# The order of the first gathers: records 1 and 2 ahead of nodes 0 and 1

## What was changed

Before the loop, GpSimd issued records 0, nodes 0, records 1, nodes 1, records 2, records 3. It now issues records 0, records 1, nodes 0, records 2, nodes 1, records 3. The same eighteen gathers are issued with the same waits for landed records and staged indices. The loop behind it is not touched.

```diff
             pool.addr_align(256, max_nops=8)
-            pool.wait_ge(staged, 1)
-            gather_rec(0)
-            pool.wait_ge(rec_in[0], 16 * GT)
-            gather_node(0)
-            pool.wait_ge(staged, 2)
-            gather_rec(1)
-            pool.wait_ge(rec_in[1], 16 * GT)
-            gather_node(1)
-            for q in range(2, RING):
+            for q in range(2):
                 pool.wait_ge(staged, q + 1)
                 gather_rec(q)
+            for q in range(2):
+                pool.wait_ge(rec_in[q], 16 * GT)
+                gather_node(q)
+                pool.wait_ge(staged, q + 3)
+                gather_rec(q + 2)
             with pool.Fori(0, TURNS) as i:
```

## The computation

```python
edge_index = jnp.stack([src, dst])
h = jnp.maximum(_layernorm(x, axis=-1), 0.0)
x = x + _L0_gnn_ref(h, src, dst, edge_attr_20, edge_weight, edge_attr_3, ...)
h = jnp.maximum(_layernorm(x, axis=-1), 0.0)
x = x + _L1_gnn_ref(h, edge_index, ...)
# inside _L0_gnn_ref, per edge:
sj = xs[idx_j]; vj = xv[idx_j]               # gathered rows of nodes
h = shifted_softplus(f_ij @ Wf1 + bf1)
W = (h @ Wf2 + bf2) * rcut_ij[:, None]       # filter from the edge's attributes
x_ij = ...                                   # products of W, sj, vj, directions
agg = jax.ops.segment_sum(x_ij, idx_i, num_segments=n)
```

## The kernel as it stood

| what | value |
|---|---|
| time, median of 3 | 777.47 us (776.21 to 777.75) |
| the profiled execution | 777.15 us, span 775.0 us |
| busy: TensorE (PE) | 677.8 us, 87% |
| busy: VectorE (DVE) | 605.7 us, 78% |
| busy: ScalarE (ACT) | 506.7 us, 65% |
| busy: GpSimd (POOL) | 427.4 us, 55% |
| gathers of records | 192 of 989 ns |
| gathers of nodes | 186 of 965 ns |
| edge loop, first gather | starts at 97.04 us |

### One profiled run, no edit

One profiled execution on the slowest core, in us unless ns is written; L12 is line 12 of the kernel. 1 busy time (PEld: TensorE's weight loads), 2 busy tenths in 40 slices (PEclk: granted clock), 3 DMA queues, 4 the chain that ended last, 5 costly groups with the idle time before them and its releaser, 6 DMA issues. The chain is left out here.

```text
span 775.0 us, 19517 instructions
## 1 busy us (share of the span) xinstructions
PE 677.8 (87%) x5495; PEld 499.7 (64%) x5572; DVE 605.7 (78%) x1698; ACT 506.7 (65%) x1440; POOL 427.4 (55%) x464
## 2 busy tenths in 40 slices
PE   1578547999999999999999999999999988999997
PEld 0477525767777677777776777777777774884433
DVE  9989725888888889888888888889888849684003
ACT  0698535778878788787887778877877735271120
POOL 4183367777767777677777776776777306100000
PEclk9999958999999999999999999999999989999999
DMA  6543034565555554554545545546557836100003
GB/s 214 194 165 138 9 113 145 163 180 162 157 161 161 166 175 140 163 178 148 178 154 153 187 140 165 175 139 185 157 142 170 102 133 142 28 1 1 0 3 130
DMA packets 33293, 104.98 MB, mean 135 GB/s; under 512 B 7901, under 2 KB 14416, under 8 KB 33016
## 3 DMA queue, kind: packets, MB, share of 16 engines
q0 software_dynamic: 21024, 82.40, 36.6%
q1 hardware_dynamic: 11570, 21.83, 8.9%
q10 hardware_dynamic: 672, 0.43, 0.2%
HBM read 91.81 MB, written 9.54 MB: 131 GB/s over the span
## 5 line engine op out<-in xcount | busy, mean ns | idle before, releaser
L753 POOL DMA_INDIRECT loop_rec<-rec_dram,loop_stage x192 | 189.9, 989 | 98.1 <-issue 52.1
L818 ACT ACTIVATE loop_shot<-loop_hot,loop_rec 128x64 f32<-128x64 f32 x744 | 197.1, 337 | 25.6 <-DVE loop_hot L894 24.5
L1030 PE MATMUL loop_psA<-loop_prod,loop_shot 128*64 128x128 f32 x2604 | 205.0, 277 | 9.9 <-ACT loop_psA L835 6.2
L759 POOL DMA_INDIRECT loop_node<-node_dram,loop_rec x186 | 179.6, 965 | 59.5 <-issue 49.4
L1030 PEld LDWEIGHTS loop_psA<-loop_prod,loop_shot 128*64 128x64 f32 x2604 | 160.3, 137 | 61.2 <-issue 44.8
L922 DVE SCALAR_TENSOR_TENSOR loop_along<-loop_node,loop_rec,loop_along 128x128 f32<-128x128 f32 x372 | 103.1, 347 | 30.2 <-ACT loop_along L825 30.2
L935 DVE TENSOR_TENSOR loop_prod<-loop_psW,loop_node 128x384 f32<-128x384 f32 x186 | 102.0, 548 | 0.0
L931 DVE TENSOR_TENSOR loop_prod<-loop_psW,loop_node 128x256 f32<-128x256 f32 x186 | 78.2, 420 | 22.2 <-PE loop_psW L1020 15.3
L1016 PE MATMUL loop_psW<-bias,ones 128*128 128x512 f32 x186 | 89.5, 481 | 0.4
L1030 PE MATMUL loop_psA<-loop_prod,loop_hot 128*64 128x128 f32 x372 | 81.0, 300 | 0.0
L1030 PE MATMUL loop_psN<-loop_node,loop_khot 128*128 128x128 bf16 (+1 forms) x295 | 65.5, 282 | 12.6 <-issue 11.9
(11 more groups left out here) (249 smaller groups left out, 1146.6 us busy)
## 6 DMA issues: line engine op xcount, KB each, us to landing
end_swap<-AT SPq DMA_DIRECT2D x2, 1600.0 KB, 13.6
loop_rec<-rec_dram,loop_stage POOLq DMA_INDIRECT x192, 2.7
loop_node<-node_dram,loop_rec POOLq DMA_INDIRECT x186
rec_dram<-sort_REC SPq DMA_DIRECT2D x1, 2656.2 KB
node_dram<-sort_X SPq DMA_DIRECT2D x10, 256.0 KB, 2.9
sort_X<-in_x_dram SPq DMA_DIRECT2D x1, 2304.0 KB
end_X<-in_x_dram SPq DMA_DIRECT2D x1, 2304.0 KB
out_dram<-end_YO SPq DMA_DIRECT2D x9, 256.0 KB, 2.0
```

Source lines behind the costliest of these rows:

```text
L753: pool.indirect_dma_start(out=rec[:, q, j, :], out_offset=None, in_=rec_dram, in_offset=bass.IndirectOffsetOnAxis(ap=stage[:, q, j:j + 1], ...
L759: pool.indirect_dma_start(out=node[:, q, j, :], out_offset=None, in_=node_dram, in_offset=bass.IndirectOffsetOnAxis(ap=rec[:, q, j, DST:DS ...
L818: last = act.activation(shot[:, p, j, c, :], hot[:, p, j, :], ACT.Copy, scale=rec[:, q, j, CO + c:CO + c + 1])
L1030: return pe.matmul(dst, left, right, start=False, stop=False, skip_group_check=True)
```

## Forecast, written ahead of the run

The prediction took the gather queue to bound the fill and TensorE the loop from 160 to 400 us. Sums starting 5 us sooner, less 0.3 us for nodes 1, gave 777.5 - 4.7 = 772.8 us, range 771.2 to 775.0.

## On the chip

New time over old: 0.9927, so faster.

The changed kernel takes 771.16 us (median of 4, 770.54 to 771.64), against 776.84 us for the kernel before (median of 4, 775.71 to 777.75): ratio 0.9927, 95% interval 0.991 to 0.9944.

The account below looks back on a forecast made before the run.

Parts of the forecast that it names:

- 777.5 less 4.7: Whole kernel: 5 us gained at the fill less 0.3 us for late nodes 1, giving 772.8 us.
- the queue of gathers sets the pace at the start: Edge loop fill: GpSimd's gather queue sets the pace; its waits of 1.70 and 1.71 us vanish, saving 2.8 us.
- records 2 arrive 6.6 us earlier: Fill: 2.8 us of waits and 3.75 us of nodes 1 gathers saved; records 2 land at 113.9, not 120.5.
- the products, which hang on nodes 0, become the limit: First sums: they also want the first products, which end at about 115.9 us, so sums start there, not at 120.9.
- nodes 0 take 4 us to land: Fill: last gather of nodes 0 starts near 107.3, estimated 4 us to land, thus 111.3; 5 us gained.
- 0.3 us go because nodes 1 land late: Second group's preparation: nodes 1 land near 119 us, just when wanted; 0.3 us taken off the gain.
- a lead won at the start reaches the end: Edge loop, 160 to 400 us: TensorE, busy 229.32 of 240 us, sets the pace, so the lead stays undiminished.
- the slow-clock stretch of TensorE merely moves forward: TensorE's first slow-clock stretch should only come earlier; no gain or loss in us was given for it.
- The way to 779 us: Slow-clock stretch grows, or late nodes 0 and 1 cost step 0 all 5 us plus 1.5; chance of slower 0.02.

## Afterwards

### Why the prediction missed, and what in it held

The main cause of the measured gain is that the edge loop fills 4.3 to 4.6 us sooner. From the first gather to the first sums the kernel took 23.89 us and 23.99 us in two traces before the change, and 19.63 and 19.34 us in two with it. Two things were changed: GpSimd's two waits of 1.7 us for landed records are filled with other gathers, and the three gathers of nodes 1 (node rows of the second group) stand behind records 2 (edge records of the third group), which TensorE turns before its first sums, and not ahead of them. Their gains do not add up. With the waits filled but nodes 1 still ahead of records 2 the fill took 21.18 us; with records 2 ahead of nodes 1 but the first wait left in place it took 19.38 us, as little as with both. Behind records 2 the first products are the next thing to be waited for, and filling the first wait makes these no earlier: they ended 19.16 us after the first gather before the change, 19.25 with the first wait left in place and 19.50 with both.

The forecast was 772.8 us, and the changed kernel took 771.16, just under the range that began at 771.2. The step that failed is the last one, 777.5 less 4.7, in which everything outside the fill was put at nothing and its spread was left out of the range. The steps, one by one:

- That the queue of gathers sets the pace at the start: right. Before the change TensorE waited 4.24 us for records 2 and began the first sums 0.4 us after it turned them.
- That records 2 arrive 6.6 us earlier: right within 0.2 us. They were turned 23.48 us after the first gather before the change (120.52 less 97.04) and 17.05 us after it with the change (112.65 less 95.60), 6.4 us earlier.
- That the products, which hang on nodes 0, become the limit: right. With the change TensorE waited 2.27 us for VectorE's products. With nodes 0 pushed behind records 2, ScalarE waited 7.80 us for them, and the fill went back to 23.12 us, though records 2 were there earliest of all.
- That nodes 0 take 4 us to land, so that 5 us are gained: this term of the sum was mis-sized, and the forecast named no row for the 4 us. ScalarE began on nodes 0 4.65 us after the start of their last gather (110.67 less 106.02). The first sums came 19.63 us after the first gather, where the forecast had 18.9, and the gain was 4.26 us. The forecast also had the products end at 115.9 us where its own rows give 115.7 (116.2 less the 0.5 us by which ScalarE would begin sooner). By the Trainium skill, DMA: Bandwidth & Descriptors, the section on the anatomy of one DMA on the software path, a transfer takes about 2.0 us and its bytes over 436,000 per us; for 128 rows of 832 numbers of four bytes that is an estimate of 3.0 us. The trace has 4.65 us with two more gathers of nodes just ahead of this one, and the measurement decides.
- That 0.3 us go because nodes 1 land late: there was no such loss. ScalarE began on nodes 1 at 118.61 us without waiting, and from the first sums to the last flush the loop took 505.11 us before and 505.12 us with the change.
- That a lead won at the start reaches the end, and the slow-clock stretch of TensorE merely moves forward: right for this change. In the first and second 4 us from the first sums on, TensorE was granted 0.50 and 0.80 before the change and 0.50 and 0.76 with it.
- That the time is 777.5 less 4.7: here the time left the range. By the fill alone, with its measured 4.26 us, it would have been 773.2 us. It came out 1.64 us under the forecast: 0.66 us because the kernel before, measured once more, has a median of 776.84 and not 777.5, and 0.98 us because the medians differ by 5.68 and not by 4.7. Between the traces 1.44 us of the span's 5.9 lay in the prologue, where the kernel before had a granted clock of 0.82 and 0.84 between 55 and 65 us, and 0.21 us behind the loop. These stretches spread from one execution to the next: the changed kernel, run again, had its first gather at 96.35 us instead of 95.60, and was ahead of the kernel before by 2.84 us (ratio 0.9971, 0.9947 to 0.9995) instead of 5.68; the kernel before, run again, took 151.66 us from the last flush to the end instead of 148.96.
- The way to 779 us, late nodes or a longer slow-clock stretch, did not come about: the loop did not grow.

How far the time fell below the forecast was partly luck. All four executions of the changed kernel in the first comparison had a mean granted clock of 0.980 or 0.982. In the second, seven of ten had 0.975 to 0.978, and the median was 773.89 us, inside the range.

That the 1.44 us of the prologue are chance is likely and not shown. Other orders of the gathers had the lowered clock there in two of three traces, but both traces of the old order had it and both of the changed order had not. The four traces with it have their first gather at 96.98 to 97.40 us, the three without at 95.60, 96.35 and 96.35; so the lowered clock goes with part of the 1.44 us, and 0.75 us come and go without it.

### What to carry to other kernels

Where a ring of buffers is filled from one queue, ask in which order its consumer will wait, and issue in that order: a transfer wanted later must not stand ahead of one wanted sooner, and a wait for an index is best filled with a transfer that needs no index. Follow the second-last wait too, for once the last one is moved away the gain ends there; here at 4.3 us, though records 2 came 6.4 us earlier. Try the smallest reordering first: moving records 2 ahead of nodes 1 alone had the whole gain of the fill. Where a small gain is forecast, take as its measure the stretch that the change acts on, and widen the range by the spread of all the others. Read the mean granted clock of every execution beside its time before a difference of medians is put down to the program.

### What the runs showed of the hardware

The smallest edit, records 2 ahead of nodes 1 only, gave more than its fill: its loop took 503.34 us and not 505.1. The likely reason shows in TensorE's clock. The windows of the changed kernel run again (us, busy of PE, PEld, DVE, ACT, POOL, then PEclk, DMA share, GB/s):

```profile
108.00:112.00 4.00, 4.00 (x14) 3.21 (x13) 0.00 (x0) 0.85 (x3) 3.08 (x4) 0.55 0.53 201
112.00:116.00 4.00, 0.86 (x7) 0.44 (x7) 3.21 (x12) 3.94 (x16) 3.09 (x4) 0.88 0.63 167
116.00:120.00 4.00, 4.00 (x22) 2.60 (x18) 2.24 (x7) 3.99 (x15) 3.08 (x4) 0.50 0.47 165
```

The same windows with records 2 ahead of nodes 1 only, where both programs had their first gather at 96.35 us:

```profile
108.00:112.00 4.00, 1.46 (x4) 1.24 (x5) 0.00 (x0) 0.97 (x4) 3.04 (x4) 0.50 0.12 19
112.00:116.00 4.00, 3.84 (x18) 3.02 (x18) 3.16 (x12) 3.94 (x15) 3.08 (x4) 0.62 0.40 96
116.00:120.00 4.00, 4.00 (x43) 2.87 (x40) 3.34 (x10) 3.21 (x11) 3.09 (x4) 1.00 0.72 239
```

In the changed kernel the filters of tiles 0 and 1 ran early, TensorE was then busy for only 0.86 of 4 us, and from 116 to 120 us it was granted 0.50, its lower level of 1.2 GHz. With the other order records 1 come later, the filters run right up to the first sums, TensorE is busy for 3.84 of 4 us, and the first sums run at the full 2.4 GHz: 43 matmuls in the next 4 us and not 22, and a matmul of the filters, 128x512, takes 0.40 us there and not 0.63. The Trainium skill, TensorE: Matmul & The Clock Gate, the section on what is actually happening, has the clock set by how busy the engine has been recently; the trace agrees, with 0.50 behind the idle stretch and 1.00 behind the busy one. Both traces start their first sums within 0.04 us of each other after the first gather (19.34 and 19.38), so the 1.95 us between their loops (505.29 and 503.34) lie behind the fill, where the windows differ in the clock. That this is the whole cause is argued and not shown: TensorE was not kept busy in the changed order to try it.

Also unexpected was how much equal programs differ outside the stretch in question, and that the clock goes with it. The last flush to the end took 148.96 and 151.66 us in two traces of the kernel before, with 0.91 and 0.83 granted from 660 to 680 us and 1.00 and 0.91 from 720 to 740. Of 31 whole executions of the kernel before, the seven with a mean clock of 0.982 or 0.984 took 772.04 to 774.95 us, and the five with 0.971 or 0.972 took 780.25 to 781.89.
